# Two waits that put GpSimd's residual additions behind VectorE's low parts in the tail of a four-layer adapter kernel

### What does this kernel compute?

```python
x = x + layer0(x)              # (128, 32, 512): channel product, weights by condition
x = x + layer1(x)              # low-rank adapter
x = x + layer2(x)              # gate/up/down MLP with adapters
xm = x * cmask[:, :, None]     # fourth layer
h = jnp.einsum('bct,bch->bht', xm, W_sess[ids]) + b_sess[ids][:, :, None]
h = jax.nn.gelu(h, approximate=False)
out = jnp.einsum('bht,hs->bst', h, W2) + b2[None, :, None]
x = x + out * tmask[:, None, :]
```

### Which lines change?

GpSimd's list in the tail gets two waits. The addition of group 1 now also waits until VectorE has made the low part of the second half of part 2, and the addition of group 2 until it has made that of part 4. No computation and no tile changes.

```diff
             gelu_low(0)
             gelu_low(1)
             residual(0)
+            pool.wait_ge(s_gl_dve, 1)
             residual(1)
             gelu_low(3)
+            pool.wait_ge(s_gl_dve, 2)
             residual(2)
```

### Where does the old version spend its time?

One profiled execution on the slowest core, in us unless ns is written; L12 is line 12 of the kernel. 1 busy time (PEld: TensorE's weight loads), 2 busy tenths in 40 slices (PEclk: granted clock), 3 DMA queues, 4 the chain that ended last, 5 costly groups with the idle time before them and its releaser, 6 DMA issues.

```text
span 164.1 us, 2614 instructions; the slowest of 8 cores (162.8 to 164.4 us)
## 1 busy us (share of the span) xinstructions
PE 152.2 (93%) x826; PEld 130.5 (80%) x826; DVE 94.6 (58%) x150; ACT 72.9 (44%) x122; POOL 68.5 (42%) x59
## 2 busy tenths in 40 slices
PE   5459899999999999999999999999999999999970
PEld 4259899888888888888888888888887988898740
DVE  3499925944597675707239833152330564779892
ACT  3012579363335616259833330353522204892740
POOL 1438306848898985311364240333322120054350
PEclk9956999999999999999999999999999999999997
DMA  4956874899999837251143041010000000000303
GB/s 99 225 152 204 213 260 88 300 252 291 241 323 304 279 95 159 77 138 16 48 127 69 0 108 51 4 48 4 0 0 0 4 0 0 0 0 4 128 9 119
DMA packets 6972, 18.21 MB, mean 111 GB/s; under 512 B 1216, under 2 KB 1872, under 8 KB 6704
## 3 DMA queue, kind: packets, MB, share of 16 engines
q1 hardware_dynamic: 5296, 11.69, 25.9%
q0 software_dynamic: 1664, 6.37, 12.8%
HBM read 17.00 MB, written 1.05 MB: 110 GB/s over the span
## 4 chain that ended last, share of the span: by engine, by line
PE 82%; DVE 9%; issue 3%; DMA 3%; ACT 1%; DVEq 1%; SPq 0%; ACTq 0%
PE turn L893 51%; PE xp L893 21%; PE rank L893 8%; DMA w0raw<-w0t 3%; DVE w0i L673 2%; DVE gl L643 1%; DVE w0sel L666 1%; PE turn L902 1%; DVE gh L841 1%; PE xp L967 1%; DVE tgm L749 1%; DVE x3s L643 0%; DVE w0pick L341 0%; ACT graw L613 0%; DVE b1l L643 0%
## 5 line engine op out<-in xcount | busy, mean ns | idle before, releaser
L893 PE MATMUL turn<-xth,wgh 128*128 128x512 f32 (+1 forms) x88 | 34.6, 393 | 0.2 <-issue 0.2
L893 PE MATMUL turn<-xth,wgl 128*128 128x512 f32 (+1 forms) x88 | 34.5, 392 | 0.0
L893 PE MATMUL turn<-xtl,wgh 128*128 128x512 f32 (+1 forms) x88 | 34.3, 390 | 0.0
L661 DVE TENSOR_TENSOR actf<-turn,sil 128x512 f32<-128x512 f32 (+1 forms) x11 | 7.6, 691 | 38.8 <-PE turn L893 37.2
L893 PE MATMUL xp<-wdh,actr 128*128 128x512 f32 (+3 forms) x98 | 28.1, 370 | 0.0
L408 POOL TENSOR_TENSOR actr<-actf,actr 128x512 fp32r<-128x512 f32 (+1 forms) x11 | 15.6, 1421 | 26.6 <-ACT actr L474 26.5
L408 POOL TENSOR_TENSOR btl<-btraw,bth 128x512 fp32r<-128x512 f32 (+1 forms) x11 | 14.0, 1274 | 24.2 <-ACT bth L474 24.2
L643 DVE TENSOR_TENSOR wgl<-wgraw,wgh 128x1024 fp32r<-128x1024 f32 (+1 forms) x11 | 15.9, 1446 | 8.2 <-ACT wgh L474 7.0
L502 ACT ACTIVATE sil<-turn 128x512 f32<-128x512 f32 (+1 forms) x11 | 6.6, 598 | 30.5 <-PE turn L893 22.1
L893 PEld LDWEIGHTS xp<-wdh,actr 128*128 128x128 f32 (+1 forms) x98 | 17.4, 189 | 2.7
L893 PEld LDWEIGHTS turn<-xtl,wgh 128*128 128x128 f32 (+1 forms) x88 | 16.3, 185 | 3.8
(11 more groups left out here) (137 smaller groups left out, 295.2 us busy)
## 6 DMA issues: line engine op xcount, KB each, us to landing
wgraw<-wgu_t SPq DMA_DIRECT2D x10, 512.0 KB
wdraw<-wd_t SPq DMA_DIRECT2D x10, 256.0 KB
xraw<-x SPq DMA_DIRECT2D x2, 512.0 KB, 6.7
out<-fo SPq DMA_DIRECT2D x3, 256.0 KB, 2.2
wgraw<-wgu_t SPq DMA_DIRECT2D x1, 384.0 KB
w0raw<-w0t SPq DMA_DIRECT2D x1, 256.0 KB, 4.6
b1raw<-b1t SPq DMA_DIRECT2D x1, 256.0 KB, 5.9
a1raw<-a1t SPq DMA_DIRECT2D x1, 256.0 KB, 7.9
```

The costliest lines, as they stand in the source:

```text
L661: nc.vector.tensor_tensor(actf[0:m, c % 2, :], bank(("up", c))[0:m, :], sil[0:m, c % 2, :], ALU.mult).then_inc(s_mul, 1)
L893: return nc.tensor.matmul(dst, stat, mov, start=start, stop=stop, skip_group_check=True)
```

### What were the times without the change?

| what | before |
|---|---|
| time, median of 3 runs | 166.57 us (165.97 to 166.75) |
| time of the profiled execution | 166.12 us |
| span in its trace, slowest core (core 4) | 164.4 us |
| spans of the eight cores | 162.8 to 164.4 us |
| busy TensorE matmul / VectorE / ScalarE / GpSimd | 93% / 58% / 44% / 42% |
| GpSimd residual additions, 128x512 | 3 of 1.27 to 1.29 us |

### What was predicted before the run?

The tail was taken as bound by a relay of short steps on ScalarE, VectorE and TensorE, not by TensorE's limit. Low parts of part 4 1.2 us earlier, less 0.15 for the store: about 1.05 net, 165.5 us, range 164.9 to 166.4.

### What happened to the run time?

Run time went down by 0.79%.

| what | before | after |
|---|---|---|
| median of 6 runs each | 165.90 us (165.55 to 166.75) | 164.64 us (164.41 to 165.07) |
| ratio, 95% interval | | 0.9921 (0.9898 to 0.9944) |
| time of the profiled execution | 166.12 us | 164.64 us |
| spans of the eight cores | 162.8 to 164.4 us | 162.1 to 162.7 us, one 161.1 |

The kernel became faster by 0.79%, about 1.3 us, between 0.6% and 1.0%.

A forecast was written before the change was run, and what follows sets the result against it.

The forecast's parts named there:

- First step: Tail, VectorE's cast of part 2: ends about 153.2, low parts 1.0 us earlier, 0.65 survives, 0.5 after group 1's moved addition.
- The predicted limit: Tail, after part 2's low parts: the next step needs ScalarE's pieces ending at 155.43, so about 0.65 of 1.0 us survives.
- Second step: Tail, low part of part 4: loses 0.97 us of waiting, partly hidden by ScalarE's high part; 1.2 us earlier altogether.
- Third step: End of kernel: group 2's addition ends at 160.3, its 256 KB store comes right before the last two; costs 0.15 us.
- The rival: Tail: cast long for its own reason, VectorE gains nothing, group 2's late store ends kernel at about 167.2 us; slower: 0.06.

### Why was the prediction right in its mechanism and wrong in its range?

**The main cause.** The kernel became faster (165.90 to 164.64 us, ratio 0.9921, 0.9898 to 0.9944), and in the tail the cause is that GpSimd's 1.3 us residual additions no longer run while VectorE casts and subtracts on operands in SBUF. Before, the cast of part 2 (the high part of group 2's gelu) took 1.45 us and ended 0.29 us after the addition of group 1; after, it takes 0.43. The first low part (a value minus its high part) of part 4 (the second half of group 3) took 1.40 us beside the addition of group 2; after, two take 0.76. With the waits left out and both additions cut to 64 columns (0.32 us each) the cast took 0.47 us and the two low parts 0.77: the additions were what held VectorE.

The Trainium skill, "SBUF — State Buffer", section "SBUF: two separate sides", says that VectorE and GpSimd share one pair of SBUF ports as an exclusive lock held for a whole instruction, which a VectorE instruction wants in a 2-port mode or, against a GpSimd operation that reads SBUF, with two SBUF inputs. The trace agrees: the held cast ended only 0.29 us after the addition, where an even sharing would have let its 0.43 us of work end inside the 1.29 us addition; no view here names the cast's mode. It agrees on who is held, too: where VectorE's low part of part 3 began first (157.02, core 4 before), it took its 0.43 us and GpSimd's own low part of part 3, begun at 157.05, took 0.99 us, against 0.73 after the change, where the two don't overlap. And it agrees on what is not held: the subtractions `x3s<-xp,x3s`, with one input in PSUM, took 0.88 us for the pair wholly inside an addition (154.03 to 155.32 after), and 0.88 us on the same core before, with GpSimd idle:

```profile
155.05 0.88 DVE L643 TENSOR_TENSOR x3s<-xp,x3s 64x256 fp32r<-64x256 f32 x2
```

**First step: the first wait frees the cast, and about 0.5 us survive.** Right. With the wait ahead of group 1's addition alone, the stretch from the start of the cast of part 2 to the start of the last two additions (VectorE's, of parts 3 and 4) fell from 8.59 to 8.16 us (medians of the eight cores), so 0.43. The predicted limit also showed: VectorE now waits 0.30 us for `x3s`, the high parts of part 4's input, which ScalarE makes in two pieces. One reading behind it was wrong: the 0.65 us that were to survive here belong to the first of these pieces, which ends at about 155.03 on core 4 before; the 155.43 that the prediction gave is the end of the second and would have left only 0.25. VectorE did start behind the first piece. The moved addition of group 1 holds the cast of part 3 only a little (0.37 us instead of 0.29).

**Second step: the low part of part 4 loses its 0.97 us of waiting, partly hidden by ScalarE; about 1.2 us in all, so 0.7 from this wait.** The mechanism was right, the size too small. With the wait ahead of group 2's addition alone the same stretch fell by 0.96 us (8.59 to 7.63), so nothing was hidden, and with both waits by 1.41. The gains of the two waits simply added.

**Third step: the late store of group 2 costs 0.15 us.** This is the term of the gain that was most mis-sized: the prediction took 0.15 us without working it out from any row, and it cost 0.54 us. The late end of the addition was foreseen well: 160.3 us was predicted, and 159.32 was measured on a core whose cast began 1.00 us earlier. The last addition ended at 159.77, so the 256 KB and the two stores of 128 KB went out as one burst of some 1.8 us. With group 2's addition cut to 64 columns, under both waits, the store went ahead and the time from the last additions to the end fell from 3.53 to 3.01 us (2.99 before the change); the median of the whole time stayed at 164.64 us. I had looked at when each store could start, not at how long its data occupy the DMA engines in front of the next.

**The sum and the range.** Predicted were 1.05 us net; the tail, from the cast of part 2 to the end of the span, gave 0.90 (11.60 to 10.70). That the two are close is partly luck: the gain was put 0.2 us too low and the store's cost 0.4 us too low, and the errors offset each other. The forecast time of 165.5 us, range 164.9 to 166.4, was missed by 0.88 us (165.52 before rounding, 164.64 measured). The step that failed most is the level that the gain was taken from: 166.57 us, the median of the first three runs before, while three more of the same kernel gave 165.55 to 165.83 and the median of all six is 165.90. That is 0.67 of the 0.88 us; 0.36 us more were gained outside the tail, which the prediction put at nothing, and 0.15 us less in it. The range allowed for the size of the gain and not for the level. From 165.90 the predicted gain would have given 164.85, inside the 164.41 to 165.07 of the runs after.

**What stays open.** The times differ by 1.26 us (0.93 to 1.69 by the interval), the tail by 0.90. The rest lies ahead of the changed waits: the cast of part 2 starts at 152.09 us before and 151.77 after, medians of the eight cores, and within the profile before it varies from 151.24 to 152.84 from core to core. Neither wait acts that early, and I don't put this to the change. The level of the kernel before moves by about as much between sets of runs: its median was 165.90 us beside the changed kernel and 166.23 beside the experiments. Why is not shown.

**The rival.** That the cast was long for a reason of its own, and that the late store would then make the kernel slower, is refuted by the 0.43 us of the cast after and the 0.47 us with short additions. Its second half was real, as the 0.54 us show.

### What carries over to other kernels?

When VectorE's time for one shape varies (here 0.43 and 1.45 us), look in the timeline for a GpSimd instruction that ends just before it does. Putting GpSimd's two additions, which had slack, behind VectorE's work on the chain freed 1.41 us here. Then follow the delayed work to its end: it fed a store that goes ahead of the last ones in the same queue, and a part of the transfer time of its data came off the gain (0.54 us for 256 KB here, which alone kept the DMA engines busy for some 0.9 us). The slack has an end elsewhere too: VectorE's bias and mask of part 3 writes into the buffer that group 1's store reads and waits for that store; after the change the store's data moved until about 157.1 us and this step began at 157.77 without a wait. Splitting the delayed addition or giving it to an engine that is free by then was not tried.

### What did the runs show that I had not expected?

With only the wait ahead of group 1's addition, TensorE stood idle about 1 us for the held low part of part 4. On two of eight cores its granted clock was at 1.2 GHz when the last products came; these took 0.41 us where core 0 took 0.28, and the last additions started 0.47 us later than the others' (8.63 against 8.16). The gap was as long on core 0 (0.99 us), so its length alone doesn't tell when that happens. It was there before the change as well: on core 6, behind an idle time of 1.02 us, the last two of the same four products took 0.35 and 0.42 us, the clock stood at 0.50 from 159.8 us on, and the last additions started 8.77 us after the cast. After the change all eight cores lay within 7.17 and 7.18 us from the cast to the last additions; before, within 8.44 and 8.77.
